# Graph attention in visits: exponents from a visit's own maxima, one merged state row, and another order on VectorE

### What does this kernel compute?

```python
xl = (x @ Wl).reshape(n, H, D)          # H = 4 heads, D = 64
xr = (x @ Wr).reshape(n, H, D)
msg = xl[src] + xr[dst]
act = jnp.where(msg > 0, msg, NEG_SLOPE * msg)
e = jnp.einsum('ehd,hd->eh', act, att)
m = jax.ops.segment_max(e, dst, num_segments=n)
p = jnp.exp(e - m[dst])
denom = jax.ops.segment_sum(p, dst, num_segments=n)
alpha = p / (denom[dst] + 1e-16)
out = jax.ops.segment_sum(alpha[..., None] * xl[src], dst, num_segments=n)
return out.reshape(n, HID) @ W_up
```

### What was edited?

The weights of a visit become exp(e - c) with c the maximum over the visit's own edges, which needs nothing from memory. What was summed is then scaled when it is merged: with m the old maximum of a node and M = max(m, c), the new sums are old x exp(m - M) + part x exp(c - M). Maxima and sums of a node lie in one row per pair of heads (`state_rows`, 2 x 65 sums and 2 maxima), read and written once a visit, into `state` and from `state_out`.

- SyncE: one store and one load a visit instead of two of each, with one wait between; the edges are those of one visit further ahead (`far`) and stand behind the load; the initial stores are four instead of two; the sums come back in ten transfers instead of five.
- VectorE: in `dve_both` the order is exponents, one-hots, masks, maxima, and then weighing, the new `dve_factor` and the sums. The sums have one product more (`part`).
- ScalarE: the exponential of the factors has twice the columns and stands at the end.
- TensorE: score rows 0 and 1, both destination groups, score rows 2 and 3, both source groups, instead of one of each in turn.

```diff
+            def store_state(v, b):
+                sp.wait_ge(state_ready, v + 2)
                 sp.sem_inc(sp_turn, 1)
+                for a, rows in enumerate(rows_at(b)):
+                    sp.dma_start(rows, state_out[a * WN:(a + 1) * WN, :]).then_inc(state_stored, 16)
...
+            def sp_front(at, after, then, far):
                 sp_edges(at)
+                for a in range(2):
+                    rows = state_dram[a, :, :].rearrange("(t p) s -> p t s", p=P)
+                    sp.dma_start(rows[:, :, 0:HH * SLOT], acc_all[:, :, a * HH:(a + 1) * HH, :].rearrange("p t h s -> p t (h s)")).then_inc(state_stored, 16)
+                    sp.dma_start(rows[:, :, HH * SLOT:ST], m_all[:, :, a * HH:(a + 1) * HH]).then_inc(state_stored, 16)
                 sp_edges(after)
                 sp_edges(then)
+                sp_edges(far)
+                sp.wait_ge(state_stored, 64)
+            def sp_both(at, before, after, then, far):
+                b_out, b_in = base_of(sp, before.v - 1), base_of(sp, before.v)
+                store_state(before.v - 1, b_out)
+                sp.wait_ge(state_stored, 32 * before.v + 96)
                 sp.sem_inc(sp_turn, 1)
+                load_state(b_in)
+                if far is not None:
+                    sp_edges(far)
...
-            def act_factor(par, v):
+            def act_factor(v):
                 act.wait_ge(m_ready, v + 1)
-                act.activation(m_s[par], m_d, ACT.Exp).then_inc(ms_ready, 1)
+                act.activation(m_s, m_d, ACT.Exp).then_inc(ms_ready, 1)
...
-                dve.tensor_reduce(cmax, fold[:, 0, :, :], AX.X, ALU.max)
-                dve.drain()
-                dve.wait_ge(m_in, 32 * v + 32)
-                dve.tensor_tensor(m_n, cmax, m_w, ALU.max)
+                dve.tensor_reduce(cmax[at.par], fold[:, 0, :, :], AX.X, ALU.max)
                 dve.drain()
...
+            def dve_factor(at):
+                v = at.v
+                dve.wait_ge(state_in, 32 * v + 32)
+                dve.wait_ge(state_stored, 32 * v + 96)
+                m_old, m_new = state[:, HH * SLOT:ST], state_out[:, HH * SLOT:ST]
+                dve.tensor_tensor(m_new, m_old, cmax[at.par], ALU.max)
+                dve.drain()
+                dve.tensor_tensor(m_d[:, 0:HH], m_old, m_new, ALU.subtract)
+                dve.tensor_tensor(m_d[:, HH:2 * HH], cmax[at.par], m_new, ALU.subtract).then_inc(m_ready, 1)
...
+                dve.tensor_tensor(part.rearrange("p (i s) -> p i s", i=HH), ps[:, 7, 0:HH * SLOT].rearrange("p (i s) -> p i s", i=HH),
+                                  m_s[:, HH:2 * HH].rearrange("p (i o) -> p i o", o=1).broadcast_to((P, HH, SLOT)), ALU.mult)
+                dve.drain()
                 for i in range(HH):
                     a = slice(i * SLOT, (i + 1) * SLOT)
+                    dve.scalar_tensor_tensor(state_out[:, a], state[:, a], m_s[:, i:i + 1], part[:, a], ALU.mult, ALU.add)
...
                 dve_exponents(before.v)
-                dve_weigh(before.u, before.v, 0)
-                dve_weigh(before.u, before.v, 1)
                 if then is not None:
                     dve_one_hots(then)
                 dve_mask_rows(at.par, at.v, 0)
                 dve_mask_rows(at.par, at.v, 1)
                 dve_maxima(at)
+                dve_weigh(before.u, before.v, 0)
+                dve_weigh(before.u, before.v, 1)
+                dve_factor(before)
                 dve_sums(before)
...
             def pe_rows_and_messages(at, after):
+                pe_score_rows(at.v, 0)
+                pe_score_rows(at.v, 1)
+                if after is not None:
+                    pe_destinations(after, 0)
+                    pe_destinations(after, 1)
+                pe_score_rows(at.v, 2)
+                pe_score_rows(at.v, 3)
+                if after is not None:
+                    pe_sources(after, 0)
+                    pe_sources(after, 1)
                 if after is not None:
                     pe_linear(after.u, after.v)
```

More of the change, by code:

```diff
@@ L129, in gnn_then_peer_ffn @@
         node_in = carve(1)
-        acc_w = carve(HH * SLOT)
+        state = carve(ST)
+        state_out = carve(ST)
         g_at = at[0]
@@ L187, in gnn_then_peer_ffn @@
         z_e = carve(T * HEADS)
-        cmax = carve(HH)
-        m_w = carve(HH)
+        cmax = [carve(HH) for _ in range(2)]
         m_neg = carve(HEADS, BF16)
-        m_n = carve(HH)
-        m_d = carve(HH)
-        m_s = [carve(HH) for _ in range(2)]
+        m_d = carve(2 * HH)
+        m_s = carve(2 * HH)
+        part = carve(HH * SLOT)
         at[0] = 0
@@ L502, in load_sums, with rows_at @@
[L502 to L512, removed]
-                sp_edges(at)
[L514 to L518, removed]
+            def rows_at(b):
+                return [state_dram[a, bass.ds(b, WN), :] for a in range(2)]
@@ L536, in sp_last @@
[L536 to L539, removed]
-                sp.sem_inc(sp_turn, 1)
[L541 to L546, removed]
+                sp_edges(far)
@@ L547, in _ @@
+            with nc.allow_non_contiguous_dma(reason="rows of a node"):
                 run_visits(sp, sp_front, sp_both, sp_last)
@@ L612, in pool_front @@
                                             bass.IndirectOffsetOnAxis(ap=idx[u][:, t:t + 1], axis=0)).then_inc(g_in[u][t // HT], 16)
-            run_visits(pool, lambda at, after, then: pool_front(at), lambda at, before, after, then: pool_front(at), lambda at: None)
+            run_visits(pool, lambda at, after, then, far: pool_front(at), lambda at, before, after, then, far: pool_front(at), lambda at: None)
             phase(pool, 2)
@@ L694, in act_mask, with act_front @@
                 act.activation(mask[at.par], oh_d[at.u], ACT.Identity, scale=BIG, bias=big_neg[:]).then_inc(mask_ready, 1)
-            def act_front(at, after, then):
+            def act_front(at, after, then, far):
                 act.wait_ge(big_ready, 1)
@@ L705, in act_front, with act_both @@
                 act_relu(after.v, 1)
-            def act_both(at, before, after, then):
+            def act_both(at, before, after, then, far):
                 act_scores(at.par, at.v)
-                act_factor(before.par, before.v)
                 act_weights(before.v)
@@ L715, in act_both @@
                     act_relu(after.v, 1)
+                act_factor(before.v)
             def act_last(at):
-                act_factor(at.par, at.v)
                 act_weights(at.v)
+                act_factor(at.v)
             run_visits(act, act_front, act_both, act_last)
@@ L1086, in dve_front, with dve_both @@
                 dve_maxima(at)
-            def dve_both(at, before, after, then):
+            def dve_both(at, before, after, then, far):
                 dve_exponents(before.v)
-                dve_weigh(before.u, before.v, 0)
-                dve_weigh(before.u, before.v, 1)
                 if then is not None:
@@ L1449, in pe_rows_and_messages, with pe_front @@
             def pe_rows_and_messages(at, after):
-                for n in range(NJ):
-                    pe_score_rows(at.v, n)
-                    if after is not None:
-                        (pe_destinations if n < 2 else pe_sources)(after, n % 2)
+                pe_score_rows(at.v, 0)
[8 more added lines that the diff above has]
+                    pe_sources(after, 1)
                 if after is not None:
                     pe_linear(after.u, after.v)
-            def pe_front(at, after, then):
+            def pe_front(at, after, then, far):
                 pe_destinations(at, 0)
@@ L1464, in pe_front, with pe_both @@
                 pe_rows_and_messages(at, after)
-            def pe_both(at, before, after, then):
+            def pe_both(at, before, after, then, far):
                 pe_scores(at.v)
```

72 lines of the change are left out of this document (30 added, 42 removed).

### What did one profiled run look like?

How to read it: one execution, slowest core, us unless ns; L and a number is a source line. 1 busy time by engine, 2 the same in 40 slices (tenths; PEclk the granted TensorE clock), 3 DMA queues, 4 the chain that set the end, 5 groups by cost and what they waited for, 6 DMA issues and landing times.

```text
span 1896.2 us, 27246 instructions
## 1 busy us (share of the span) xinstructions
PE 1549.4 (82%) x8466; PEld 1018.8 (54%) x8510; DVE 1109.1 (58%) x3243; ACT 393.8 (21%) x628; POOL 433.0 (23%) x421
## 2 busy tenths in 40 slices
PE   4836777777666677676578999999899999999997
PEld 2623444444343444343346787786567667766764
DVE  6643444454444454443363676776868668668764
ACT  0103333333233333232122121211011000000000
POOL 0015555555555555554000000000000000000000
PEclk9977777777777777777689999999999999999999
DMA  5046554454554544446321000015112212111031
GB/s 176 0 118 145 106 105 103 102 108 104 97 104 106 100 105 105 100 104 90 126 90 45 25 12 25 25 57 183 51 50 82 82 50 82 38 50 47 31 111 46
DMA packets 99023, 155.73 MB, mean 82 GB/s; under 512 B 40540, under 2 KB 65244, under 8 KB 98976
## 3 DMA queue, kind: packets, MB, share of 16 engines
q0 software_dynamic: 21120, 63.66, 16.8%
q1 hardware_dynamic: 77856, 91.48, 15.5%
HBM read 136.03 MB, written 19.04 MB: 82 GB/s over the span
## 4 chain that ended last, share of the span: by engine, by line
PE 45%; DVE 2%; issue 1%; PEld 1%; ACT 1%; DMA 0%; DVEq 0%; PEldq 0%; ACTq 0%; SPq 0%
PE ps L1586 14%; PE ps L1568 13%; PE ps L1529 11%; PE ps L1551 3%; PE ps L1496 2%; PE ps L1538 1%; PE ps L1577 1%; DVE arena L1264 1%; DVE arena L1272 1%; PEld ps L1568 0%; PE ps L1505 0%; PEld ps L1551 0%; ACT arena L734 0%; DMA slot<-acc_rows 0%; DVE xs L1130 0%
## 5 line engine op out<-in xcount | busy, mean ns | idle before, releaser
L1586 PE MATMUL ps<-slot,arena 128*128 128x512 f32 x480 | 212.2, 600 | 5.3 <-DVE arena L1284 2.9
L611 POOL DMA_INDIRECT slot<-xl_rows,arena x176 | 202.0, 1148 | 51.3 <-issue 48.7
L611 POOL DMA_INDIRECT arena<-xl_rows,arena x176 | 197.9, 1124 | 51.8 <-issue 50.1
L1568 PE MATMUL ps<-arena,slot 128*128 (+2 forms) x960 | 206.6, 376 | 2.9 <-ACT arena L785 2.9
L1568 PEld LDWEIGHTS ps<-arena,slot 128*128 128x128 f32 x960 | 182.4, 191 | 23.7 <-issue 3.7
L1431 PE MATMUL ps<-ident,arena 128*128 128x16 f32 x176 | 40.5, 348 | 182.2 <-DVE arena L1041 182.2
L1264 DVE SCALAR_TENSOR_TENSOR arena<-arena 128x128 f32<-128x128 f32 x640 | 171.5, 346 | 12.7 <-DMA arena<-comp_rows 8.5
L1376 PE MATMUL ps<-arena 128*128 128x512 bf16 x308 | 136.0, 585 | 39.5 <-DVE arena L1022 26.9
L1586 PEld LDWEIGHTS ps<-slot,arena 128*128 128x128 f32 x480 | 92.4, 193 | 116.1 <-issue 112.4
L1431 PEld LDWEIGHTS ps<-ident,arena 128*128 128x128 f32 x176 | 35.9, 286 | 204.6 <-DVE arena L1041 202.9
L1272 DVE SCALAR_TENSOR_TENSOR arena<-arena 128x128 f32<-128x128 f32 x480 | 136.8, 347 | 9.3 <-issue 0.5
(11 more groups left out here) (240 smaller groups left out, 2248.2 us busy)
## 6 DMA issues: line engine op xcount, KB each, us to landing
arena<-comp_rows SPq DMA_DIRECT2D x40, 576.5 KB, 3.7
arena<-in_dst SPq DMA_DIRECT2D x44, 512.0 KB
slot<-in_down_t POOLq DMA_DIRECT2D x3, 2048.0 KB, 8.6
slot<-in_up POOLq DMA_DIRECT2D x3, 2048.0 KB, 10.2
comp_rows<-arena SPq DMA_DIRECT2D x10, 576.5 KB, 2.9
xs<-in_x SPq DMA_DIRECT2D x4, 1024.0 KB, 10.7
out<-xs SPq DMA_DIRECT2D x4, 1024.0 KB
acc_rows<-arena SPq DMA_DIRECT2D x90, 32.5 KB
```

Source lines behind the costliest of these rows:

```text
L611: pool.indirect_dma_start(gath[u][:, t, :], None, xl_dram[:, :], bass.IndirectOffsetOnAxis(ap=idx[u][:, t:t + 1], axis=0)).then_inc(g_in[u ...
L1568: last = pe.matmul(banks(6, 2)[:, j * GT:j * GT + n], dn_s[q][:, k, j * P:(j + 1) * P], hg[:, k, :], start=(k == 0), stop=(k == KD - 1))
L1586: last = pe.matmul(banks(2 + 2 * i + n), v_t[:, b, i * P:(i + 1) * P], up_s[q][:, b, n * 512:(n + 1) * 512], start=(b == 0), stop=(b == EB ...
```

### What were the times without the change?

| | us |
|---|---|
| median of 3 executions | 1902.07 (1899.01 to 1903.76) |
| the profiled execution | 1898.03 |
| its span, first to last instruction | 1896.2 |
| mean granted clock of TensorE | 0.874 |
| TensorE, VectorE, ScalarE, GpSimd busy | 1549.4, 1109.1, 393.8, 433.0 |

### What happened to the run time?

Change in run time: -9.1%.

The changed kernel took 1729.71 us (1725.67 to 1730.56, three executions) against 1902.07: a ratio of 0.909, 95% interval 0.906 to 0.912. The forecast was 1771 us in a range of 1712 to 1825. The profiled execution took 1725.67 us, its span is 1723.7.

What follows compares the result with a forecast made beforehand. SyncE's two serial round trips were taken to bound steps of 17.66 us; a computing ring of 12.7 + 1.2 + 0.5 = 14.4 would save 133.5 us over 41 steps, 2.5 given back: 1771 us, range 1712 to 1825.

Steps and rivals of the forecast that it cites:

- the ring: Visits before the change: SyncE's own chain, two round trips to memory in series, set steps of 17.66 us.
- SyncE's loop: SyncE's queue per visit after the change: 10.4 us with one round trip left, 12.8 if that trip's wait is longer.
- the round trips: SyncE's store-to-load waits before: 5.63 us for maxima, said to run beside gathers, against 3.23 for sums.
- the rivals of SyncE: SyncE's remaining round trip sets the step: still the bound, 15.2 us, 1804 us, chance 0.05; or slower than before, chance 0.02.
- The computing ring: Scores, score rows, copies, masks, maxima, weighing, sums across TensorE, ScalarE and VectorE: 12.7 us a step at full clock.
- The clock: TensorE's 2.8 us idle before the sums brings a low-clock stretch each step, adding 1.2 + 0.5 us.
- the first rival: Visits: the clock hardly falls, ring or gathers set 12.7 us, 1702 us; 1726 with gathers at 13.3; chance 0.15.
- The gathers: GpSimd's eight gathers per visit: 11.7 to 13.3 us, taken as 12.7, lengthened beside VectorE's weighing.
- The ends: Outside the steady steps: 2 us gained at the start, 1.5 and 3 us lost at the end, net +2.5.

Runs made afterwards that it cites:

- e2: The kernel before with only VectorE's order changed: one-hots, masks and maxima first, then weighing and sums; 1901.5 us, ratio 1.002.
- e12: The changed kernel with a second round trip on SyncE, storing only the two maxima of each row (8 bytes) and waiting for them; 1880.9 us, ratio 0.982.
- e5: The changed kernel with 12 unused multiplications added on TensorE in its idle before the sums; 1681.6 us, ratio 0.881.
- e1: The changed kernel with weighing put back right behind the exponents on VectorE, ahead of one-hots, masks and maxima; 1653.9 us, ratio 0.872.
- e9: e1 with GpSimd's small instruction ahead of the eight gathers replaced by a plain semaphore count; 1657.2 us, ratio 0.870.
- e10: e9 with the edges of visits 1 and 2 also loaded ahead of the four initial stores; 1643.3 us, ratio 0.862.
- e4: The changed kernel with 20 unused multiplications added on TensorE in its idle before the sums; 1739.4 us, ratio 0.916.
- e6: The changed kernel with a second round trip on SyncE, storing the same 528-byte state rows again and waiting for them; 1748.9 us, ratio 0.918.

### Why the prediction came out as it did

**The bound of before and its removal: shown.** The prediction took SyncE's two serial round trips for the ring. e2 leaves both in place and gains nothing; e12 gives back something like the removed one and returns to 17.0 us a step. What was left of SyncE's loop was worked out as 10.4 us and came to 10.5. That exponents need nothing from memory any more is a part of the change that no run tried by itself.

**A reason inside it was wrong: the round trips.** I laid the longer round trip of the maxima (5.63 against 3.23) on the gathers beside it, and therefore allowed the merged row the same: a loop of up to 12.8. e12 shows that rows of 8 bytes are enough for it. The merge took away not one of two equal trips but the dear one. This cost the forecast nothing, as I had taken 10.4, but it fed the rivals of SyncE.

**The computing ring: right in mechanism, 0.8 us too long at full clock.** 12.7 was forecast; e5 shows 11.9. The term that was too long is TensorE's: "two score rows (0.39 each, pipelined a little closer), both destination groups (1.04 each)" put score rows 2 and 3 at 4.5 us. They start at 3.99, in e5 as in the step above, since two score rows took 0.39 together and both groups 1.90. ScalarE's copies then took 1.08 instead of 1.2, so the second masks start at 5.5 instead of 6.1 (508.90 - 503.37). From there to the weighing it is 2.9 us instead of 3.1, and the sums start at 9.72, not 10.4.

**The clock: 1.4 us a step instead of 1.7, by two errors against each other.** The idle was forecast at 2.8 us and is 2.89. A fall in each step was forecast; 37 came in 41 steps, on the sums and the next scores, as forecast. What was mis-sized is the stretch and its price. The sum took a stretch of 5.05 us, the mean of ten from before: 1.2 us for its first 3.5 and 0.5 for the rest. Each stretch now is 3.4 us long, so the 0.5 didn't come, and the 3.4 alone cost 1.4, not 1.2. The price holds wherever the stretch lies: 3.66 - 2.25 = 1.41 with all of it on the sums, 0.58 + 0.85 = 1.43 with part of it on the scores. Why the stretches are all of one length here was not tried.

Both terms together are 1.1 us a step, 45 us in all, against an error of 41 in the time: the start took 3 of them back.

The Trainium skill, "TensorE: Matmul & The Clock Gate", section "HAM oscillation — how this bites in real kernels", says that a wait for data that recurs in a loop throttles the engine anew each time; its case has waits of 3 to 5 us. The trace agrees in kind, at a wait of 2.89 us: 37 low stretches in 41 steps, and none in e5, where the wait was filled.

**How near a rival came.** Steps of 13.31 us lie at the lower edge of the band that the forecast had (13.3 to 15.6), and 1730 us is nearer to the 1726 of the first rival, with gathers at 13.3 us, than to the forecast's 1771. The time alone would not tell them apart; the rows do. TensorE idles 2.89 us for the weighing in each step and hardly ever for gathered rows, the clock does fall, and e5, which changes nothing for the gathers, runs at 11.9.

**The gathers: 11.5 us, not 12.7.** This was no term of the sum, but the bound of the first rival, and there it was wrong: in e1, where TensorE waits for gathered rows, they come at 11.46 us a visit. I had added two fully stretched gathers to a pitch of 11.65 "where nothing held it", but that pitch already held one: at 175.81, beside VectorE's weighing at 174.53, a gather took 2.12 us.

The Trainium skill, "SBUF — State Buffer", section "SBUF: two separate sides", describes an exclusive lock between GpSimd and a VectorE instruction with two inputs from SBUF. The trace agrees in kind (gathers of 1.8 us beside the weighing, 0.95 elsewhere), and e9 fits it, if the stall moved there as it seems; no run here took VectorE's second input away to prove it.

**The ends.** Behind the visits 4.4 us were lost where 4.5 were forecast. At the start I forecast 2 us gained "behind the same bytes in the queue"; it was 1.1 lost. The bytes were the same, the rows were not: four stores of 1408 rows instead of two. The edges of visit 1 went out at 153.05 before; in the changed kernel their first load began at 145.91, but took 5.71 us to issue, and the second followed at 151.87. e10 shows that 14 us lay there for a kernel bound by the gathers.

**What I did not see.** That the new order of VectorE was worth undoing. I had its price (2.36 us on the path, and the idle and the clock that come of it) but not the comparison: with weighing first the step falls to the pace of the gathers.

### What carries over to other kernels?

When a round trip leaves a serial queue, look at what kind of row it moved: here the wait for a trip of 8-byte rows was near three times that for rows of 528 bytes, so merging small state into a larger row was worth more than the count of trips says. An order that was hidden by one bound must be priced again once that bound goes; here the rest of the change gave 244 us and the order took some 70 of them back. And an idle of 2.9 us ahead of TensorE's next work cost 1.4 us more than itself: filling it to length gave that back (e5), filling it beyond did not (e4), and moving the late work off the ring gave most (e1).

### What was not expected of the hardware?

- Storing 128 rows of 8 bytes and waiting took SyncE 5.1 us a time, 128 rows of 528 bytes 1.8 us (waits alone, e12 and e6).
- The fourth of four stores of 1408 rows each, one of 8-byte rows, took 8.97 us to issue and the 4 KB load behind it 5.71; the same shape as the second of the four took 0.92.
- Where the steps were alike, their lengths repeated in a pattern of eight, from 12.85 to 13.45 us and each within about 0.06. The low stretches were of one length, 3.4 us, and lay at another place in each of the eight: in seven on the sums, in most of these on the next scores too, and in the eighth an idle of 2.90 us was followed by none.
